# Expert results added straight into the residual rows in DRAM, on one core of a Trainium2 chip

## Chip, cores and metric

The kernel runs on one core of one Trainium2 chip. The metric is the device time of one execution in microseconds (us); less is better. Before the change three timed runs took 1742.33, 1748.67 and 1754.18 us.

## What is computed

The input is 16 sequences of 512 rows (tokens) with 128 numbers each. Four layers follow one another, and the third kind of layer, the mixture of experts, occurs twice:

```
x = time_mix_and_channel_mix(x)        # recurrent mixing, then a small feed-forward net
x = x + experts(normalize(x))          # first time
x = x + linear_attention(normalize(x))
x = x + experts(normalize(x))          # second time

# experts, for each row h = normalize(x):
probs = softmax(h @ router_w.T)                    # 8 experts
take the two largest; their probs are the gates    # the other six have gate 0
out = sum over the two experts e of gate_e *
      ((gelu(h @ wg_e.T + bg_e) * (h @ w1_e.T + b1_e)) @ w2_e.T + b2_e)    # hidden width 512
```

## The kernel before

**Stages.** `program` (L1385) calls one function for each stage, and a stage ends for all engines together: `setup`, `time_mix`, `channel_mix`, `experts` (first), `attention`, `experts` (second), `finish`. The residual rows x of all 8192 tokens stay in SBUF for the whole program (`m.X`, 128 partitions, 64 tiles of 128 rows). Within a stage each engine runs its own loop, `pipelined` (L64): in step s it runs its parts one after another in the order in which they are written, the part with lag g for item s - g. Items are sequences (16), or expert tiles (39). Semaphores order the engines; nothing reorders an engine's own list.

**Routing** (`Route`, L600 to 869) rides in `channel_mix` and in `attention`. It normalizes the updated rows, finds the two best experts and the gates of each token (`rank`, `place`), counts a slot for each row in the list of its expert, and GpSimd sends each normalized row twice, once to each expert's list in DRAM (`send`, L653, indirect DMAs of 128 rows, eight for a sequence). A row in the list has 130 numbers: 128 values, its token's number and the number of its first expert. The gates stay in SBUF (`m.gates`, L753 and L754). `fill_tails` (L860, queue of SyncE) writes 512 filler rows into a spare area and behind each expert's list; a filler row's token number is out of bounds.

**Experts** (L872). 39 tiles of 512 rows, each of one expert. For each tile SyncE loads the weights (512 KB up, 320 KB down), the biases and the rows; TensorE transposes the rows; ScalarE and GpSimd split weights into a high and a low part (`low`, L945, on GpSimd); TensorE forms gate and up products in four chunks (`up`, L976, three matmuls of 512 columns each); ScalarE applies gelu (L1026), VectorE multiplies (`hidden`, L1049); TensorE multiplies down (`down`, L997); VectorE adds the second bias (`bias`, L1059, writes `yt`); GpSimd scatters the 512 result rows with four indirect DMAs (`store`, L952) into `ys`, which has two places for each token, one for its first and one for its second expert. Which place it is VectorE works out in `places` (L1063 and L1068): token number, plus 8192 where this tile's expert isn't the token's first.

The order of the parts around the change: TensorE `transpose` (lag 1), `up` chunks 0 and 1 (lag 2), `down` (lag 3), `up` chunks 2 and 3 (lag 2). VectorE `x_low` (1), `places` (2), `hidden` 0 and 1 (2), `bias` (3), `hidden` 2 and 3 (2). GpSimd `low` (1), `store` (3). `places` of tile i waits until the four scatters of tile i - 2, which used the same buffer, have landed (L1067); the same wait stands in `bias` (L1057). `up` chunk 2 of tile i waits for `hidden` chunk 0 of the same tile (L983).

**Combining.** `combine_parts` (L1073) gives `attention` and `finish` the same two parts. SyncE fetches for each sequence both sets of results, 256 KB each, from `ys`; VectorE adds gate times result to the residual, eight instructions on 128x128 (L1095), with a wait for itself between the first four and the last four. In `attention` this is the VectorE part with lag 2, ahead of `stats`. `finish` (L1361) does nothing else and then stores each sequence to `out`.

**Attention** (L1104), one sequence for a step: VectorE's parts in order are `denominator` (lag 6), `normalize` (3), `route.place` (8), `outputs` (6), `route.normalize` (7), `softplus` (5), `add` (2), `stats` and `aggregate` (2), `route.rank` (7), `update` (6), `matrices` (5), `route.stats` (6). GpSimd's are `route.rstd` (7), `route.send` (8), `rstd` (2).

## Time before, and how its profile is read

| | us |
|---|---|
| median of three timed runs | 1748.67 |
| lowest and highest | 1742.33, 1754.18 |
| span of the profiled execution, first to last instruction | 1743.7 |
| its stages, from the trace: to the first experts | 0 to 490 |
| first experts (39 tiles) | 490 to 909 |
| attention | 909 to 1266 |
| second experts (39 tiles) | 1266 to 1685 |
| finish | 1686 to 1743.7 |

The profiled execution has no time of its own beside its span. The median of the timed runs is 5.0 us above the span.

How to read it: PE is TensorE, PEld its weight loads, DVE VectorE, ACT ScalarE, POOL GpSimd, SP SyncE; a name with q (SPq) is that engine's sequencer issuing DMAs. L952 is line 952 of the kernel before. "x4" counts merged instructions. "[2.94 <-DMA ...]" is idle time of the engine just ahead of the instruction and what ended it. PEclk is the granted TensorE clock as a share of full speed (1.00 is 2.4 GHz, 0.50 is 1.2 GHz). Waits are put down to the releaser that came last by the trace.

### The profile page before, as it was taken

The page shows a single profiled execution, that of the slowest core. Times are in us where ns is not written, and L with a number is a line of the kernel's source. Part 1 is how long each engine was busy: PE and PEld are TensorE (multiplying, and loading weights), DVE is VectorE, ACT ScalarE, POOL GpSimd, SP SyncE. Part 2 cuts the span into 40 slices and gives each one's busy share as a digit, 9 for nine tenths or more (in the row PEclk, how much of TensorE's full clock was granted, in tenths as well). Part 3 has the DMA queues.
Part 4 walks back from the last instruction along what each step waited for, and adds up shares of the span by engine and source line. Part 5 has one row for each costly group of instructions (what it writes and reads, how often), then busy time and mean ns, then how long its engine had stood idle before and what let it go on. Part 6 is the DMA issues. An engine that isn't in the chain of part 4 may idle for free. (4 is left out here: it accounts for less than half of the span.)

```text
span 1743.7 us, 29049 instructions
## 1 busy us (share of the span) xinstructions
PE 1389.5 (80%) x7752; PEld 1108.5 (64%) x7752; DVE 1058.7 (61%) x3083; ACT 767.6 (44%) x1148; POOL 918.9 (53%) x823
## 2 busy tenths in 40 slices
PE   3666488888559999999956888888489999999930
PEld 2334366776458888888843565656368888888830
DVE  5999667777534555554535688785445545545536
ACT  4565365555134443443325666664043443443300
POOL 4665226666645666666641246454545666565620
PEclk9788799999679999999987899896589999999975
DMA  4000001111144444444312112100244444444327
GB/s 133 1 0 0 6 9 36 36 35 35 67 152 127 138 141 126 133 144 131 124 40 59 39 49 72 56 31 32 86 152 128 131 143 126 127 145 130 110 72 226
DMA packets 117167, 153.71 MB, mean 88 GB/s; under 512 B 27014, under 2 KB 76188, under 8 KB 117106
## 3 DMA queue, kind: packets, MB, share of 16 engines
q1 hardware_dynamic: 98498, 117.99, 22.6%
q0 software_dynamic: 18176, 33.88, 5.6%
q10 hardware_dynamic: 432, 1.13, 0.2%
q8 instruction: 26, 0.43, 0.1%
q14 instruction: 35, 0.29, 0.1%
HBM read 110.11 MB, written 46.47 MB: 90 GB/s over the span
## 5 line engine op out<-in xcount | busy, mean ns | idle before, releaser
L952 POOL DMA_INDIRECT expert_results<-experts_y_tm,experts_places x312 | 305.0, 977 | 311.1 <-DVE experts_y_tm L1059 235.7
L1026 ACT ACTIVATE experts_gelu<-bank,experts_b_bg 128x512 f32<-128x512 f32 x312 | 214.4, 688 | 459.8 <-PE bank L974 455.9
L997 PEld LDWEIGHTS bank<-experts_w_down,experts_hidden 128*128 128x128 f32 x2496 | 290.4, 192 | 9.5 <-issue 2.7
L997 PE MATMUL bank<-experts_w_down,experts_hidden 128*128 128x128 f32 x2496 | 291.2, 275 | 1.9 <-issue 1.9
L1049 DVE SCALAR_TENSOR_TENSOR experts_hidden<-bank,experts_b_bg,experts_gelu 128x512 f32<-128x512 f32 x312 | 226.4, 745 | 102.1 <-ACT experts_gelu L1026 97.1
L972 PE MATMUL bank<-experts_x_high,experts_w_up_high 128*128 128x512 f32 x624 | 263.5, 422 | 23.4 <-DVE experts_hidden L1049 23.1
L973 PE MATMUL bank<-experts_x_low,experts_w_up_high 128*128 128x512 f32 x624 | 248.6, 398 | 0.0
L974 PE MATMUL bank<-experts_x_high,experts_w_up_low 128*128 128x512 f32 x624 | 248.3, 398 | 0.0
L945 POOL TENSOR_TENSOR experts_w_up_low<-experts_w_up,experts_w_up_high 128x1024 fp32r<-128x1024 f32 x78 | 185.4, 2377 | 35.3 <-ACT experts_w_up_high L1016 34.7
L1068 DVE TENSOR_TENSOR experts_places<-experts_to_second,experts_token_first 128x4 uint32<-128x4 f32 x78 | 59.4, 762 | 216.6 <-DMA expert_results<-experts_y_tm,experts_places 216.4
L659 POOL DMA_INDIRECT expert_rows_in<-cmix_r_normed,cmix_slot_lists x128 | 129.5, 1012 | 72.8 <-DVE cmix_slot_lists L761 36.5
L659 POOL DMA_INDIRECT expert_rows_in<-attn_r_normed,attn_slot_lists x128 | 124.3, 971 | 70.4 <-issue 36.2
L972 PEld LDWEIGHTS bank<-experts_x_high,experts_w_up_high 128*128 128x128 f32 x624 | 118.7, 190 | 58.7 <-DVE experts_hidden L1049 36.9
L974 PEld LDWEIGHTS bank<-experts_x_high,experts_w_up_low 128*128 128x128 f32 x624 | 118.5, 190 | 29.1
L973 PEld LDWEIGHTS bank<-experts_x_low,experts_w_up_high 128*128 128x128 f32 x624 | 119.1, 191 | 21.6
L1016 ACT ACTIVATE experts_w_up_high<-experts_w_up 128x1024 fp32r<-128x1024 f32 x78 | 82.7, 1061 | 51.0 <-DMA experts_w_up<-in_moe_up 49.5
L1302 PE MATMUL bank<-attn_x_fm,attention_weights 128*128 128x512 f32 x128 | 70.7, 686 | 29.1 <-ACT attn_x_fm L1244 19.5
L966 PE MATMUL bank<-constants,experts_x_tm 128*128 128x128 f32 x312 | 48.7, 280 | 48.4 <-DMA experts_x_tm<-expert_rows_in 44.7
L1037 DVE COPY experts_token_first<-experts_x_tm 128x8 f32<-128x8 f32 x78 | 18.9, 242 | 102.1 <-ACT experts_x_high L1010 102.1
L966 PEld LDWEIGHTS bank<-constants,experts_x_tm 128*128 128x128 f32 x312 | 39.8, 144 | 59.7 <-DMA experts_x_tm<-expert_rows_in 47.0
L568 PE MATMUL bank<-cmix_x_mixed,mix_weights 128*128 128x512 f32 x128 | 67.1, 655 | 5.0 <-DVE cmix_x_mixed L490 3.1
L1302 PEld LDWEIGHTS bank<-attn_x_fm,attention_weights 128*128 128x128 f32 x128 | 24.0, 209 | 73.8 <-ACT attn_hidden_qk L1261 29.8
(274 smaller groups left out, 2510.5 us busy)
## 6 DMA issues: line engine op xcount, KB each, us to landing
experts_w_up<-in_moe_up SPq DMA_DIRECT2D x78, 512.0 KB, 4.5
experts_w_down<-in_moe_down SPq DMA_DIRECT2D x78, 320.0 KB, 2.9
experts_x_tm<-expert_rows_in SPq DMA_DIRECT2D x78, 260.0 KB, 3.9
attn_y_rows<-expert_results SPq DMA_DIRECT2D x32, 256.0 KB
fin_y_rows<-expert_results SPq DMA_DIRECT2D x32, 256.0 KB, 3.1
expert_results<-experts_y_tm,experts_places POOLq DMA_INDIRECT x312, 3.4
expert_rows_in<-filler_rows SPq DMA_DIRECT2D x18, 260.0 KB, 2.6
residual<-in_x SPq DMA_DIRECT2D x16, 256.0 KB, 2.9
```

The source lines that it names most:

```text
L659: pool.indirect_dma_start(self.xs, bass.IndirectOffsetOnAxis(ap=self.idx[b][:, k, j:j + 1], axis=0), self.nt[b][:, j, :], None).then_inc(s ...
L945: pool.tensor_tensor(wl[b][:], w[b][:], wh[b][:], ALU.subtract).then_inc(wl_ready, 1)
L952: pool.indirect_dma_start(ys, bass.IndirectOffsetOnAxis(ap=ids[b][:, j:j + 1], axis=0), yt[b][:, j, :], None, bounds_check=2 * TOKENS - 1, ...
L966: last = pe.transpose(psT[:, j * P:(j + 1) * P], xt[b][:, j, 0:P], m.ident)
L972: pe.matmul(out, lh, rh, start=True, stop=False)
L973: pe.matmul(out, lh, rl, start=False, stop=False)
L974: return pe.matmul(out, ll, rh, start=False, stop=True)
L997: last = pe.matmul(psY[b][:, j * P:(j + 1) * P], hd[b][:, c, j * P:(j + 1) * P], wd[b][:, c * P:(c + 1) * P], start=c == 0, stop=c == HID - 1)
L1016: act.activation(wh[b][:], w[b][:], ACT.Copy).then_inc(wh_ready, 1)
L1026: act.activation(gl[c % 2][:], psG[c % 2][:], ACT.Gelu, bias=bu[b][:, HID + c:HID + c + 1]).then_inc(gelu_done, 1)
L1049: dve.scalar_tensor_tensor(hd[b][:, c, :], psU[c % 2][:], bu[b][:, c:c + 1], gl[c % 2][:], ALU.add, ALU.mult).then_inc(h_ready, 1)
L1302: pe.matmul(psH[c % 2][:], w, xf[b][:], start=True, stop=True).then_inc(up_done, 1)
```

## The change

- Rows in the experts' lists have 132 numbers: both gates travel with the row. Filler rows name 512 dump rows behind the residual rows, one each, and have gates of 0.
- `channel_mix` also stores the updated residual rows to a DRAM tensor `res` (16 DMAs of 256 KB on SyncE's queue).
- The experts' `places` picks the row's gate and converts the token number; `bias` writes `yb`, and a second VectorE instruction multiplies it by the gate into `yt`. The four scatters add into `res` (the DMA reads the row, adds, writes). Since two tiles can hold the same token, the scatters of a tile are issued only when those of the tile before have landed.
- `attention` loads the residual rows of a sequence with one DMA (256 KB) instead of fetching two and adding; it stores its updated rows to `out`. The second experts stage adds into `out`.
- `finish` and `combine_parts` are gone. The spare area's fill stands behind the wait in `fill_tails`.

The diff, cut to its core:

```diff
@@ channel_mix, SyncE
+            pipelined(sp, SEQS, (3, store_x(sp, m, res, x_updated, stored)))
             route.fill_tails(sp)
+            sp.wait_ge(stored, SEQS * 16)
+def store_x(sp, m, res, x_updated, stored):
+    def part(i, b, h):
+        sp.wait_ge(x_updated, i + 1)
+        sp.dma_start(rows_of(res, i), tiles(m.X, i)).then_inc(stored, 16)
+    return part
@@ Route
-            g = tiles(m.gates, i)
-            dve.tensor_copy(g[:, :, 0], self.inv[:])
-            dve.tensor_tensor(g[:, :, 1], self.ex[:, :, E], self.inv[:], ALU.mult)
+            dve.tensor_copy(self.nt[b][:, :, R_GATE], self.inv[:])
+            dve.tensor_tensor(self.nt[b][:, :, R_GATE + 1], self.ex[:, :, E], self.inv[:], ALU.mult)
     def begin(self, dve):
+        dve.tensor_copy(self.m.filler[:, :, R_TOKEN], self.m.const[:, C_DUMP:C_DUMP + T4])
     def fill_tails(self, sp):
+        sp.wait_ge(self.step, SEQS * self.STEPS + 1)
         rows = self.xs[DUMMY:DUMMY + ROWS, :].rearrange("(p r) d -> p (r d)", p=P)
         sp.dma_start(rows, self.m.filler[:].rearrange("p r d -> p (r d)")).then_inc(self.filled, 16)
-        sp.wait_ge(self.step, SEQS * self.STEPS + 1)
@@ experts, GpSimd store
                 pool.wait_ge(ids_ready, i * 2 + 2)
+                if b == 1:
+                    pool.wait_ge(y_out[0], h * (T4 * 16) + T4 * 16)
+                elif past(h, 1):
+                    pool.wait_ge(y_out[1], h * (T4 * 16))
                 for j in range(T4):
-                    pool.indirect_dma_start(ys, bass.IndirectOffsetOnAxis(ap=ids[b][:, j:j + 1], axis=0), yt[b][:, j, :], None,
-                                            bounds_check=2 * TOKENS - 1, oob_is_err=False).then_inc(y_out[b], 16)
+                    pool.indirect_dma_start(res, bass.IndirectOffsetOnAxis(ap=ids[b][:, j:j + 1], axis=0), yt[b][:, j, :], None,
+                                            compute_op=ALU.add).then_inc(y_out[b], 16)
@@ experts, VectorE bias and places
-                dve.tensor_tensor(yt[b][:], psY[b][:].rearrange("p (j c) -> p j c", c=P), b2, ALU.add).then_inc(y_ready, 1)
+                dve.tensor_tensor(yb[:], psY[b][:].rearrange("p (j c) -> p j c", c=P), b2, ALU.add).then_inc(y_biased, 1)
+                dve.wait_ge(y_biased, i + 1)
+                dve.tensor_tensor(yt[b][:], yb[:], gt[b][:].unsqueeze(2).to_broadcast([P, T4, P]), ALU.mult).then_inc(y_ready, 1)
-                dve.tensor_scalar(to[:], mt[b][:, :, 1], ..., float(TOKENS), ALU.not_equal, ALU.mult).then_inc(ids_ready, 1)
+                for k, is_mine in enumerate((ALU.is_equal, ALU.not_equal)):
+                    last = dve.scalar_tensor_tensor(go[:, k, :], first, mine, mt[b][:, :, R_GATE - P + k], is_mine, ALU.mult)
+                last.then_inc(ids_ready, 1)
                 dve.wait_ge(ids_ready, i * 2 + 1)
                 if past(h, 1):
                     dve.wait_ge(y_out[b], h * (T4 * 16))
-                dve.tensor_tensor(ids[b][:], to[:], mt[b][:, :, 0], ALU.add).then_inc(ids_ready, 1)
+                dve.tensor_tensor(gt[b][:], go[:, 0, :], go[:, 1, :], ALU.add)
+                dve.tensor_copy(ids[b][:], mt[b][:, :, R_TOKEN - P]).then_inc(ids_ready, 1)
@@ attention
-            pipelined(sp, SEQS, (0, fetch(sp)))
+            def load(i, b, h):
+                if past(h, 1):
+                    sp.wait_ge(x_in[b], h * 16)
+                sp.dma_start(tiles(m.X, i), rows_of(res, i)).then_inc(x_in[b], 16)
+            pipelined(sp, SEQS, (0, load), (7, store_x(sp, m, out, x_updated, stored)))
-                      (7, route.normalize(dve)), (5, softplus), (2, add(dve)), (2, stats), (2, aggregate),
+                      (7, route.normalize(dve)), (5, softplus), (2, stats), (2, aggregate),
@@ program
-        experts(nc, m, xs, ys, moe_up, moe_b, moe_down, "experts2")
-        finish(nc, m, ys, out)
+        experts(nc, m, xs, out, moe_up, moe_b, moe_down, "experts2")
```

The waits of `load_down` (L934) and `down` (L994) for `y_ready` now name `y_biased`.

## Rows read from the trace of the kernel before

**Rows 1.** Busy time in stretches (TensorE, weight loads, VectorE, ScalarE, GpSimd; clock; DMA share; GB/s).

```profile
262.00:480.00 218.00, 174.67 (x1087) 141.38 (x1085) 156.55 (x721) 101.29 (x179) 145.43 (x153) 0.88 0.13 42
...
610.00:700.00 90.00, 87.65 (x537) 75.96 (x536) 45.73 (x81) 36.69 (x54) 55.62 (x44) 1.00 0.43 133
...
1684.00:1744.00 60.00, 0.00 (x0) 0.00 (x0) 36.46 (x128) 0.00 (x0) 0.00 (x0) 0.50 0.72 210
```

**Rows 2.** Who waited for whom, 520 to 880 us: total us, times, longest.

```profile
DVE experts_places L1068 <- DMA expert_results<-experts_y_tm,experts_places: 106.2, 36, 4.5
POOL expert_results L952 <- DVE experts_y_tm L1059: 102.5, 35, 3.6
...
PE bank L972 <- DVE experts_hidden L1049: 11.4, 34, 2.2
```

**Rows 3.** Timeline of one expert tile (start us, us, engine, line, operation, [idle before]).

```profile
626.26 0.68 DVE L1059 TENSOR_TENSOR experts_y_tm<-bank,experts_w_down 128x512 f32<-128x512 f32 x1
...
627.91 0.99 POOL L952 DMA_INDIRECT expert_results<-experts_y_tm,experts_places  x1 [2.92 <-DVE experts_y_tm L1059]
...
631.77 0.97 POOL L952 DMA_INDIRECT expert_results<-experts_y_tm,experts_places  x1 [0.30 <-issue]
...
631.88 3.73 PE L997 MATMUL bank<-experts_w_down,experts_hidden 128*128 128x128 f32 x32
632.75 2.38 POOL L945 TENSOR_TENSOR experts_w_up_low<-experts_w_up,experts_w_up_high 128x1024 fp32r<-128x1024 f32 x1
634.39 0.77 DVE L1068 TENSOR_TENSOR experts_places<-experts_to_second,experts_token_first 128x4 uint32<-128x4 f32 x1 [2.94 <-DMA expert_results<-experts_y_tm,experts_places]
635.08 1.40 DVE L1049 SCALAR_TENSOR_TENSOR experts_hidden<-bank,experts_b_bg,experts_gelu 128x512 f32<-128x512 f32 x2
...
635.88 0.50 PE L972 MATMUL bank<-experts_x_high,experts_w_up_high 128*128 128x512 f32 x1 [0.27 <-DVE experts_hidden L1049]
...
636.40 0.67 DVE L1059 TENSOR_TENSOR experts_y_tm<-bank,experts_w_down 128x512 f32<-128x512 f32 x1
```

**Rows 4.** Instructions of one tile name: duration in ns, min/median/max.

```profile
L1068 DVE TENSOR_TENSOR experts_places<-experts_to_second,experts_token_first x78: 161/820/1199, 501.3 to 1665.4; 128x4 uint32<-128x4 f32 x78
L952 POOL DMA_INDIRECT expert_results<-experts_y_tm,experts_places x312: 970/972/1012, 516.0 to 1679.8; - x156
...
DMA to landing us min/median/max: 2.1/3.4/4.7
```

**Rows 5.** Groups by line and form: busy us, mean ns, idle before.

```profile
L317 DVE TENSOR_TENSOR tmix_y_fm<-tmix_y_fm,tmix_one_over_den 128x512 f32<-128x512 f32 x16 | 11.2, 703 | 0.1
...
L659 POOL DMA_INDIRECT expert_rows_in<-attn_r_normed,attn_slot_lists x128 | 124.3, 971 | 70.4 <-issue 36.2 <-DVE attn_slot_lists L761 34.2
```

**Rows 6.** DMA issues, KB each, median us to landing.

```profile
experts_b_bg<-in_moe_b SPq DMA_DIRECT2D x78, 4.0 KB, 3.0
```

**Rows 7.** Timeline from the last scatters into the last stage.

```profile
1679.77 0.97 POOL L952 DMA_INDIRECT expert_results<-experts_y_tm,experts_places  x1 [0.30 <-issue]
1685.89 7.07 SPq L1085 DMA_DIRECT2D fin_y_rows<-expert_results  x6
```

**Rows 8.** Timeline of VectorE in attention, one step.

```profile
1062.66 0.75 DVE L1219 SCALAR_TENSOR_TENSOR attn_out_fm<-bank,attn_z,attn_g_fm 128x512 f32<-128x512 f32 x1
...
1066.35 1.13 DVE L1095 SCALAR_TENSOR_TENSOR residual<-attn_y_rows,gates,residual 128x128 f32 x4
1067.63 1.14 DVE L1095 SCALAR_TENSOR_TENSOR residual<-attn_y_rows,gates,residual 128x128 f32 x4 [0.15 <-DVE residual L1095]
1068.91 0.87 DVE L1170 BATCH_NORM_STATS2 attn_stats<-residual 128x6 f32 x4
...
1079.30 0.75 DVE L1219 SCALAR_TENSOR_TENSOR attn_out_fm<-bank,attn_z,attn_g_fm 128x512 f32<-128x512 f32 x1
```

**Rows 9.** Busy time in stretches of attention, columns as in Rows 1.

```profile
1062.00:1079.00 17.00, 14.81 (x82) 10.08 (x82) 15.19 (x71) 11.43 (x16) 9.80 (x10) 1.00 0.20 62
1079.00:1096.00 17.00, 15.64 (x71) 10.68 (x71) 12.45 (x52) 10.70 (x14) 8.80 (x9) 0.80 0.19 62
```

More of the change, by code:

```diff
@@ L103, in __init__ @@
         self.ones = sb("ones", [P, P])
-        self.gates = sb("gates", [P, TILES, 2])
         self.carry = sb("next_slot", [P, E])
@@ L887, in experts @@
         xt = [sb(f"x_tm{b}", [P, T4, ROWW]) for b in range(2)]
-        mt = [sb(f"token_first{b}", [P, T4, 2]) for b in range(2)]
-        to = sb("to_second", [P, T4])
+        mt = [sb(f"token_first_gates{b}", [P, T4, ROWW - P]) for b in range(2)]
+        go = sb("gate_if_chosen", [P, 2, T4])
+        gt = [sb(f"gate{b}", [P, T4]) for b in range(2)]
         ids = [sb(f"places{b}", [P, T4], U32) for b in range(2)]
@@ L993, in down @@
                 if past(i, 2):
[L994 removed]
+                    pe.wait_ge(y_biased, i - 1)
                 for j in range(T4):
@@ L1067, in places, with attention @@
                     dve.wait_ge(y_out[b], h * (T4 * 16))
[L1068 removed]
+                dve.tensor_tensor(gt[b][:], go[:, 0, :], go[:, 1, :], ALU.add)
+                dve.tensor_copy(ids[b][:], mt[b][:, :, R_TOKEN - P]).then_inc(ids_ready, 1)
             pipelined(dve, XTILES, (1, x_low), (2, places), (2, hidden((0, 1))), (3, bias), (2, hidden((2, 3))))
[L1073 to L1104 removed]
+def attention(nc, m, res, xs, out):
     ctx, sb, sem = phase(nc, "attn")
     with ctx:
[L1109 removed]
+        x_in = [sem(f"x_in{b}") for b in range(2)]
+        stored = sem("stored")
         st = [sb(f"stats{b}", [P, T4, 6]) for b in range(2)]
@@ L1358, in _ @@
                       (6, project), (5, product), (5, sums))
[L1361 to L1382 removed]
 def program(nc, x, vecs, consts, wa, wb, wr, rows, moe_up, moe_b, moe_down, out):
     xs = nc.dram_tensor("expert_rows_in", [DUMMY + ROWS, ROWW], FP32, kind="Internal").ap()
[L1387 removed]
+    res = nc.dram_tensor("residual_rows", [RES_ROWS, P], FP32, kind="Internal").ap()
     with ExitStack() as ctx:
@@ L1392, in program @@
             time_mix(nc, m, x, XP)
-            channel_mix(nc, m, XP, xs)
-        experts(nc, m, xs, ys, moe_up, moe_b, moe_down, "experts1")
-        attention(nc, m, ys, xs)
-        experts(nc, m, xs, ys, moe_up, moe_b, moe_down, "experts2")
-        finish(nc, m, ys, out)
+            channel_mix(nc, m, XP, xs, res)
+        experts(nc, m, xs, res, moe_up, moe_b, moe_down, "experts1")
+        attention(nc, m, res, xs, out)
+        experts(nc, m, xs, out, moe_up, moe_b, moe_down, "experts2")
 def constants():
```

87 lines of the change are left out of this document (24 added, 63 removed).

## The prediction

> **What bounds the kernel now.** I read the stretches by stage first. In the experts stages TensorE is busy 87.65 of 90 us at full clock, which looks like a TensorE bound [rows 1]; the last stage has only VectorE and DMA in it. Then the waits: in 360 us of the first experts stage TensorE waits 34 times for `hidden` (L1049), and VectorE waits 36 times, 106.2 us in all, for the scatters to land before `places` (L1068) [rows 2]. So I followed one tile by its timeline [rows 3]. The reader is to see a closed loop between VectorE and GpSimd in it:
>
> - `bias` 626.26 to 626.94; GpSimd's first scatter starts at 627.91, 0.97 us later;
> - four scatters, 627.91 to 632.74: 0.97 each with 0.30 between;
> - `low` (L945) follows at once on GpSimd, 632.75 to 635.13;
> - the scatters have landed at 634.39, when `places` starts, but it ends only at 635.16, with `low`. Alone it takes 161 ns, its median is 820 [rows 4]: a VectorE instruction with two SBUF operands stands still until GpSimd's ends;
> - `hidden` 0 and 1, 635.08 to 636.48, and `bias` of the next tile at 636.40.
>
> That is 636.40 - 626.26 = 10.14 us, all of it one chain: 0.68 + 0.97 + 4.83 + 2.39 + about 1.3. TensorE finished `down` at 635.61 and waited 0.27 us for `hidden` [rows 3]. So the period of a tile is the loop's, and TensorE needs 10.14 - 0.27 = 9.87 us of it. What is added to this loop is added to the time 76 times (38 periods in each of two stages); what runs beside it costs nothing. The landing is not in the loop by 820 - 161 = 0.66 us.
>
> **What the change removes.** `finish`: the last scatter is issued at 1679.77 and takes some 2.4 to land, the first fetch starts at 1685.89, and the span ends at 1743.7 [rows 7]. Nothing takes its place, so the end comes at about 1684: -60 us, nearly certain.
>
> In attention two blocks of four instructions and a self-wait go, 1066.35 to 1068.91: 2.56 us of VectorE's step, 16 times, 41 us at most [rows 8]. From the first `outputs` to the next there are 16.64 us without a wait of VectorE in them: it is the bound of that step. But the gain stops at the next limit. In the same step TensorE is busy 14.81 us, and GpSimd has 9.80 us of work between two of its waits; with about 0.9 us for each hand-over and VectorE's work between them that chain is some 14.5 us. I take 15.0, so 1.6 us for a step. Where the clock is lower VectorE has slack already (12.45 busy of 17 at 0.80 [rows 9]) and nothing is won. About nine of 16 steps are of the first kind: 14 us; while the pipeline fills, two or three adds stand on the path: 6 us. Together -20, bounds 0 and -41. The load of 256 KB replaces two of 256 KB and is no later. Its stores (16, on SyncE's queue, between loads that run several steps ahead) are waited for by nothing but the end of the stage.
>
> **What it adds outside the experts.** In `channel_mix` 16 stores of 256 KB at a DMA share of 0.13 [rows 1], which hide behind VectorE's and TensorE's work; without that cover 16 times some 3 us. The gates' two instructions only change their target. The spare fill moved behind the wait makes nine fills in a row in place of eight, one SyncE issue of about 1 us; GpSimd's last eight scatters, 10 us, cover it. Rows of 132 in place of 130 numbers: nothing. Taken as 0, bounds 0 and +5.
>
> **What it adds to the loop of a tile.**
>
> 1. The multiplication by the gate, 128x512 with both operands in SBUF: 703 ns for its like [rows 5]; with the self-wait between it and the bias 0.74 us. GpSimd is idle then, waiting for it, so no port holds it up. It is between `bias` and the scatters: all of it in the loop.
> 2. `places`: the two selecting instructions stand ahead of the wait for the landing, in 2.94 us of idle time [rows 3]: free. Behind it the addition takes the place of the old one, and ends with `low`; the conversion follows it: +0.10 us. Sum of 1 and 2: 0.84 us, well known.
> 3. The issue of four adding scatters. A plain one takes 0.97 us, with or without the bounds check (972 and 971 ns [rows 4, 5]), so dropping the check gives nothing. No row shows an adding one. Below: 0, the same instruction with a flag. Above: it must describe two reads and a write for each row in place of one and one; if all of the 0.97 us is writing such lists, +0.97. I take +0.15 each, near the plain row, as all rows are of 128 rows and don't part fixed from growing cost: +0.60 for four.
> 4. The landing. The add must read DRAM before it writes. A scatter lands in 2.1 us at best, a small load from DRAM takes 3.0 [rows 4, 6], so the landing is later by 0 to 3.0 us. 0.66 us are hidden under `low`. I take 0.9 later, 0.25 exposed; with 3.0 it is 2.3.
> 5. The wait for the scatters of the tile before: `places` has already waited for their landing half a loop earlier on VectorE, so GpSimd finds it fulfilled. 0. Filler rows that were dropped now move: 3584 of 19968 rows in a stage, in the same four DMAs.
>
> Together 0.84 + 0.60 + 0.25 = 1.69 us for a tile, 10.14 to 11.83, times 76 = +128 us. TensorE's 9.87 us are well below that.
>
> At term 3 the Trainium skill can be weighed. In "Collectives: The Full Stack", part 3, it says that an add in the DMA is slow not by its arithmetic but because each piece needs two read descriptors where a copy needs one. No row here shows an adding DMA. By that rule, with the read list as what sets the issue, it is the upper end of term 3, the second rival below.
>
> **Sum.** The loop and the stages are read from an execution with a span of 1743.7 us; the median of the timed runs is 5.0 above it, and I count from the median. 1748.7 - 60 - 20 + 0 + 128 = 1797 us. The gains pay for 80 / 76 = 1.05 us of loop growth; 0.84 is certain, so the answer hangs on terms 3 and 4.
>
> **Rivals.**
>
> - *The adding scatter costs like a plain one* (terms 3 and 4 zero). Loop +0.84, +64 us, and attention gives 20 to 25: 1748.7 - 60 - 23 + 64 = 1730. For it: all scatters in the trace take the same 0.97 us whatever their rows and targets, and 0.66 us of slack under `low`. Against it: each DMA has to read before it writes. It is faster by 1% only while the loop grows by less than 0.87 us ((83 - 17) / 76).
> - *Issue doubles* (term 3 at its upper end). 4 x 0.97 + 0.84 + 0.25 = 5.0 us for a tile, +380: 2049. The slower side: it decides from 0.05 us per scatter on. Against it: 0.97 us for 128 rows would then have no fixed part.
> - *The clock drops.* A loop of 11.8 leaves TensorE idle 17% of the time. Stages in which it is as idle have a granted clock of 0.80 to 1.00, and 0.88 over `channel_mix`, while the experts stage, 97% busy, has 1.00 [rows 1, 9]. At 0.92, 16% of the time is at the low level (1.2 GHz), where a tile needs 2 x 9.87 = 19.7 us. Rate 0.84 / 11.8 + 0.16 / 19.7 = 1 / 12.6, so 0.8 us more for a tile, +61: 1858. Against it: the idle time is one short gap in a tile, and in the experts stage no dip is seen at all.
> - *Attention gives nothing* and the scatter is plain: another limit takes its place at once (TensorE at 14.81 to 15.64 of 17 us). 1748.7 - 60 + 64 = 1753. It would also be the outcome if the adds weren't on its path.
>
> **How the numbers follow.** Forecast (1797, own range 1766 to 1840) 0.42; plain-cost scatter 0.32, of which 0.20 are below -1% (1731) and 0.12 within it; issue doubles 0.09; clock drops 0.09; attention gives nothing 0.08. About 1%, 17 us, is what a measurement can tell from no change. Faster 0.20, same 0.12 + 0.08 = 0.20, slower 0.42 + 0.09 + 0.09 = 0.60. Predicted: 1797. The range goes from 1716, attention at twice what I take with a plain scatter, to 1925: an issue longer by 0.4 each, with the landing as taken, is (0.84 + 1.6 + 0.3) x 76 = 208, so 1877, and 48 more are for either the clock or a later landing (0.6 us a tile). It leaves out the doubled issue.
>
> **What would show each step right or wrong.** Right: the page ends with an experts stage, its last scatters at the end of the chain. The distance from one `bias` to the next is 11 to 12.5 us (10.1 now), made of 0.7 us more between `bias` and the first scatter, scatters of 1.0 to 1.3 us, and `places` ending behind `low`. TensorE's wait for `hidden` grows from 0.27 to some 2 us a tile, and its busy share in the stage falls to 80 to 90%. Attention is 335 to 340 us in place of 356. Wrong: scatters at 0.97 us and `places` still ending with `low` (then 1730); scatters near 2 us; a granted clock under 0.97 in the experts stage; VectorE's waits for landing above 4 us, which would put the landing, not the issue, at the head of the loop.

## The result and the profile after

| | before | after |
|---|---|---|
| median, us | 1748.0 (1742.33 to 1754.18, 4 runs) | 1917.72 (1908.08 to 1923.54, 4 runs) |
| ratio, 95% interval | | 1.0977 [1.0932, 1.1021] |
| span of the profiled execution, us | 1743.7 | 1914.0 |
| mean granted clock | 0.893 | 0.866 |

The change makes the kernel slower by 9.8%. The forecast was 1797 us, slower by 2.8%: the sign is right, the time is inside the range (1716 to 1925), and the size is off by 121 us.

The stages moved like this (time from one stage's first work to the next one's, before and after): up to the first experts 490.5 to 491.7 us, first experts 419.1 to 538.4, attention 356.5 to 346.5, second experts 419.8 to 537.4, and the stage that combined at the end (57.8) is gone. 1.2 + 119.3 - 10.0 + 117.6 - 57.8 = 170.3 us, which is the difference of the spans (1914.0 - 1743.7).

The page after, in its two rows of scatters and the row of the queue that GpSimd fills:

```profile
L960 POOL DMA_INDIRECT residual_rows<-experts_y_tm,experts_places x156 | 242.7, 1556 | 184.5 <-DVE experts_y_tm L1069 137.3
L960 POOL DMA_INDIRECT out<-experts_y_tm,experts_places x156 | 241.7, 1550 | 184.5 <-DVE experts_y_tm L1069 137.3
```

```profile
q0 software_dynamic: 53120, 37.79, 14.1%
```

An adding scatter occupies GpSimd for 1.556 us where the plain one took 0.972 [rows 4]. One tile after, by its timeline, VectorE first and then GpSimd:

```profile
633.68 0.68 DVE L1067 TENSOR_TENSOR experts_y_biased<-bank,experts_w_down 128x512 f32<-128x512 f32 x1
634.39 0.69 DVE L1069 TENSOR_TENSOR experts_y_tm<-experts_y_biased,experts_gate 128x512 f32<-128x512 f32 x1
...
638.66 0.34 DVE L1076 SCALAR_TENSOR_TENSOR experts_gate_if_chosen<-xperts_token_first_gates,tile_first 128x4 f32<-128x4 f32 x2
645.10 0.51 DVE L1081 TENSOR_TENSOR experts_gate<-experts_gate_if_chosen 128x4 f32<-128x4 f32 x1 [6.10 <-DMA residual_rows<-experts_y_tm,experts_places]
645.54 0.15 DVE L1082 CAST experts_places<-xperts_token_first_gates 128x4 uint32<-128x4 f32 x1
645.61 1.40 DVE L1057 SCALAR_TENSOR_TENSOR experts_hidden<-bank,experts_b_bg,experts_gelu 128x512 f32<-128x512 f32 x2
646.93 0.68 DVE L1067 TENSOR_TENSOR experts_y_biased<-bank,experts_w_down 128x512 f32<-128x512 f32 x1
...
636.08 1.56 POOL L960 DMA_INDIRECT residual_rows<-experts_y_tm,experts_places  x1 [3.74 <-DVE experts_y_tm L1069]
...
641.66 1.56 POOL L960 DMA_INDIRECT residual_rows<-experts_y_tm,experts_places  x1 [0.30 <-issue]
642.65 2.93 POOL L948 TENSOR_TENSOR experts_w_up_low<-experts_w_up,experts_w_up_high 128x1024 fp32r<-128x1024 f32 x1
```

It is the loop of [rows 3], piece for piece, 646.93 - 633.68 = 13.25 us long. The table has the medians of the tiles of the first experts stage, in us:

| piece of the loop | before | after | grown |
|---|---|---|---|
| `bias` to the end of what is scattered | 0.67 | 1.40 | +0.73 |
| to the first scatter | 0.96 | 0.98 | +0.02 |
| four scatters | 4.83 | 7.14 | +2.31 |
| end of the last scatter to the end of `low` | 2.39 | 2.37 | -0.02 |
| gate or places end after `low` | 0.03 | 0.03 | 0 |
| to the next `bias` | 1.24 | 1.31 | +0.07 |
| tile | 10.13 | 13.24 | +3.11 |

The pitch of the scatters is 1.86 us, 1.56 of issue and the same 0.30 between two as before. 76 x 3.11 = 236 us, the 119 + 118 of the two stages.

A trap in reading this: the row of `gate` says that 6.10 us of idle ended with a DMA, and the list of waits of 520 to 880 us puts it among the largest:

```profile
DVE experts_gate L1081 <- DMA residual_rows<-experts_y_tm,experts_places: 135.3, 27, 6.1
POOL residual_rows L960 <- DVE experts_y_tm L1069: 96.6, 26, 3.7
...
PE bank L980 <- DVE experts_hidden L1057: 61.0, 27, 3.4
```

So the landing seems to set the loop. But `gate`, two operands in SBUF, starts at 645.10 and stands until `low` is over (642.65 + 2.93 = 645.58); it takes 161 ns at best and 584 in the median, so some 0.42 us of slack are left. TensorE's wait for `hidden` is 2.3 us a tile in the mean (61.0 / 27) and between 0.7 and 3.4, and its busy share is 84%; the clock is 0.90 in place of 1.00:

```profile
600.00:1000.00 400.00, 335.06 (x1828) 286.13 (x1827) 173.39 (x362) 126.37 (x182) 259.52 (x151) 0.90 0.49 101
```

### The profile page after: what moved, and what is told of

It is laid out like the page before. It is cut to its first block and busy times, and to the rows that moved or that the text cites. A ratio compares the mean times of both kernels' runs of the same rounds, so it can differ in the third digit from the quotient of the medians.

```text
span 1914.0 us, 28382 instructions
## 1 busy us (share of the span) xinstructions
PE 1472.4 (77%) x7752; PEld 1168.8 (61%) x7752; DVE 1032.8 (54%) x3063; ACT 767.9 (40%) x1148; POOL 1098.6 (57%) x822
## 3 DMA queue, kind: packets, MB, share of 16 engines
q0 software_dynamic: 53120, 37.79, 14.1%
## 5 line engine op out<-in xcount | busy, mean ns | idle before, releaser
L980 PE MATMUL bank<-experts_x_high,experts_w_up_high 128*128 128x512 f32 x624 | 296.8, 476 | 165.8 <-DVE experts_hidden L1057 165.8
L960 POOL DMA_INDIRECT residual_rows<-experts_y_tm,experts_places x156 | 242.7, 1556 | 184.5 <-DVE experts_y_tm L1069 137.3
L960 POOL DMA_INDIRECT out<-experts_y_tm,experts_places x156 | 241.7, 1550 | 184.5 <-DVE experts_y_tm L1069 137.3
L981 PE MATMUL bank<-experts_x_low,experts_w_up_high 128*128 128x512 f32 x624 | 280.5, 450 | 0.0
L982 PE MATMUL bank<-experts_x_high,experts_w_up_low 128*128 128x512 f32 x624 | 280.3, 449 | 0.0
L948 POOL TENSOR_TENSOR experts_w_up_low<-experts_w_up,experts_w_up_high 128x1024 fp32r<-128x1024 f32 x78 | 225.2, 2887 | 33.4 <-ACT experts_w_up_high L1024 33.4
L1081 DVE TENSOR_TENSOR experts_gate<-experts_gate_if_chosen 128x4 f32<-128x4 f32 x78 | 43.3, 555 | 370.6 <-DMA residual_rows<-experts_y_tm,experts_places 186.6
L982 PEld LDWEIGHTS bank<-experts_x_high,experts_w_up_low 128*128 128x128 f32 x624 | 138.1, 221 | 35.6
L981 PEld LDWEIGHTS bank<-experts_x_low,experts_w_up_high 128*128 128x128 f32 x624 | 138.6, 222 | 27.5
L1045 DVE COPY xperts_token_first_gates<-experts_x_tm 128x16 f32<-128x16 f32 x78 | 22.2, 285 | 101.2 <-ACT experts_x_high L1018 101.2
```

Source lines behind the costliest of these rows:

```text
L948: pool.tensor_tensor(wl[b][:], w[b][:], wh[b][:], ALU.subtract).then_inc(wl_ready, 1)
L960: pool.indirect_dma_start(res, bass.IndirectOffsetOnAxis(ap=ids[b][:, j:j + 1], axis=0), yt[b][:, j, :], None, compute_op=ALU.add).then_in ...
L980: pe.matmul(out, lh, rh, start=True, stop=False)
L981: pe.matmul(out, lh, rl, start=False, stop=False)
L982: return pe.matmul(out, ll, rh, start=False, stop=True)
```

## The experiments

The theory after the result: the issue of the adding scatters, 0.58 us longer, four of them in the loop, is 2.31 of the 3.11 us; the multiplication is 0.73, the conversion 0.07, and landing, clock and the added wait nothing. The times are medians. The kernel before, run beside the first four experiments, took 1741.9 us (14 runs), so that the kernel after stands at 1.0977 x 1741.9 = 1912 us in their company; beside the later ones the kernel before took 1741.6 us (order of `places`, `low` on VectorE), 1744.8 (64 rows) and 1746.5 (ScalarE, second target).

### Plain scatters in the kernel after

```diff
-                    pool.indirect_dma_start(res, bass.IndirectOffsetOnAxis(ap=ids[b][:, j:j + 1], axis=0), yt[b][:, j, :], None,
-                                            compute_op=ALU.add).then_inc(y_out[b], 16)
+                    pool.indirect_dma_start(res, bass.IndirectOffsetOnAxis(ap=ids[b][:, j:j + 1], axis=0), yt[b][:, j, :], None).then_inc(y_out[b], 16)
```

> The kernel after with the adding taken off its scatters: they write the same 512-byte rows to the same places, but replace the residual instead of adding to it (so the results of the two experts of a token are not summed; that part is left out). Theory (the issue of an adding scatter, 1.56 us on GpSimd where a plain one takes 0.97, sets the loop): each issue is 0.97 us again, the four 4.83 us and not 7.14, a tile 13.24 - 2.31 = 10.93 us, and the time 1917.7 - 76 x 2.31 = 1742 us. Rival 1 (the later landing is what the loop waits for, the issue would stay): the period falls by the difference of the landings, at most 1.0 us, so not under 12.2 us and 1842 us. Rival 2 (the destination, rows of the residual instead of rows of a result tensor, makes the issue long): 1.56 us stays and so does 1917.

Measured: 1731.3 us (1731.0 to 1734.4), 0.9934 [0.9895, 0.9974] of before.

```profile
L960 POOL DMA_INDIRECT residual_rows<-experts_y_tm,experts_places x156 | 150.4, 964 | 186.3 <-DVE experts_y_tm L1068 148.7
```

The issue is 0.964 us again, the tile 10.90 us (four scatters 4.78, all other pieces as after). Both rivals fall: the new destination has no part in it, and the landing isn't behind the 2.31 us. One argument of the call is worth 181 us. It also says what the rest of the change would be by itself: 0.7% less time than before.

### Adding scatters in the kernel before

```diff
+            for k in range(2 * SEQS):
+                sp.dma_start(ys[k * SEQ:(k + 1) * SEQ, :].rearrange("(p r) d -> p (r d)", p=P), m.zeros[:]).then_inc(route.filled, 16)
...
-                                            bounds_check=2 * TOKENS - 1, oob_is_err=False).then_inc(y_out[b], 16)
+                                            bounds_check=2 * TOKENS - 1, oob_is_err=False, compute_op=ALU.add).then_inc(y_out[b], 16)
```

> The kernel before with adding scatters into its own result rows, which SyncE fills with zeros once ahead of the first experts (in the second experts stage the results of the first are still in the rows and are added to: the values of the second layer differ there); the multiplication by gates, the stages that combine and everything else are as before. Theory (+0.58 us per issue, four in a tile, all in the loop): a tile 10.13 + 2.31 = 12.44 us, 76 of them +176 us, 1924 us. Rival 1 (the issue is long only beside the multiplication or the wait for the previous tile, which the kernel after has added): 0.97 us stays and the time is within 1% of before, 1748 us. Rival 2 (landing an adding row later, 1.0 us of which 0.66 are slack): a tile 10.5 us, 1774 us.

Measured: 1914.4 us (1911.4 to 1917.8), 1.0964 [1.0930, 1.0998].

```profile
641.24 1.56 POOL L954 DMA_INDIRECT expert_results<-experts_y_tm,experts_places  x1 [2.89 <-DVE experts_y_tm L1061]
...
646.82 1.56 POOL L954 DMA_INDIRECT expert_results<-experts_y_tm,experts_places  x1 [0.30 <-issue]
...
653.67 1.56 POOL L954 DMA_INDIRECT expert_results<-experts_y_tm,experts_places  x1 [2.91 <-DVE experts_y_tm L1061]
```

653.67 - 641.24 = 12.43 us for a tile, 12.44 expected. The same argument alone, with nothing else of the change, costs 172 us, and needs neither the multiplication nor the wait for the previous tile.

### The multiplication left out

```diff
-                dve.tensor_tensor(yb[:], psY[b][:].rearrange("p (j c) -> p j c", c=P), b2, ALU.add).then_inc(y_biased, 1)
-                dve.wait_ge(y_biased, i + 1)
-                dve.tensor_tensor(yt[b][:], yb[:], gt[b][:].unsqueeze(2).to_broadcast([P, T4, P]), ALU.mult).then_inc(y_ready, 1)
+                dve.tensor_tensor(yt[b][:], psY[b][:].rearrange("p (j c) -> p j c", c=P), b2, ALU.add).then_inc(y_ready, 1)
```

> The kernel after without the multiplication by the gates (that part is left out: unweighted results are added); bias writes the tile that is scattered. Theory (the multiplication stands in the chain of a tile with its full 0.73 us): a tile 12.5 us, and the time 1917.7 - 76 x 0.73 = 1862 us. Rival (the chain runs through the landing or through GpSimd alone, and the multiplication is beside it): over 1900 us, with the 0.73 us back as a wait for something else.

Measured: 1855.3 us (1850.8 to 1859.6), 1.0631 [1.0592, 1.0670]; a tile 12.50 to 12.53. The whole 0.73 us was in the loop (1912 - 1855 = 57 us, 55 expected).

### Attention without the adds, in the kernel before

```diff
-                dve.wait_ge(combined, 2 * i + 2)
...
-                      (7, route.normalize(dve)), (5, softplus), (2, add(dve)), (2, stats), (2, aggregate),
+                      (7, route.normalize(dve)), (5, softplus), (2, stats), (2, aggregate),
...
-            pipelined(sp, SEQS, (0, fetch(sp)))
```

> The kernel before whose attention stage neither fetches nor adds the first experts' results (that part of the residual is left out there; the last stage still adds the second's). Theory (the 2.56 us of adds in each step are mostly not the limit: other waits end the step): about -10 us as between the two traces, 1738 us. Rival 1 (the forecast's: nine of 16 steps gain 1.6 us and the head 6): -20 us, 1728 us. Rival 2 (VectorE is the bound in every step): -41 us, 1707 us. Rival 3 (the loads and stores that the kernel after has put into this stage took part of the gain away): clearly more than 10 us here, with the attention stage under 346 us.

Measured: 1735.6 us (1730.4 to 1742.6, 10 runs), 0.9964 [0.9938, 0.9991]: 6 us, at most 11. Most of the other 35 of the 41 us stay in VectorE's waits: its busy time in the stage falls from 249 to 213 us, and its idle time grows from 107 to 131. The two rows of waits for TensorE in the attention stage, in the kernel before, then in this one, then in the kernel after:

```profile
DVE attn_logits L714 <- PE bank L797: 22.0, 7, 5.1
DVE residual L1228 <- PE bank L1351: 20.2, 10, 9.0
```

```profile
DVE attn_logits L714 <- PE bank L797: 41.2, 16, 5.1
DVE residual L1226 <- PE bank L1348: 23.7, 14, 9.1
```

```profile
DVE attn_logits L719 <- PE bank L801: 42.3, 16, 5.1
DVE residual L1209 <- PE bank L1338: 24.6, 14, 11.5
```

In the kernel before VectorE waits for the router's logits in 7 of 16 steps; without the adds in all 16. TensorE is the next limit (busy 264 of the 300 us from 940 to 1240 in this run), and it is much nearer than 1.6 us. Only the 6 us of the medians are sure as the adds' worth. By the traces the stage takes 343 us here and 346.5 in the kernel after, against 356.5 before; but the same stage takes 349 us in the kernel before with only the experts' order changed, so single traces of it differ by 7 us, and they can't tell the adds from the new loads and stores.

### The loop cut: gate and places first in VectorE's turn

```diff
+                dve.wait_ge(ids_ready, i * 2 + 2)
                 dve.tensor_tensor(yt[b][:], yb[:], gt[b][:].unsqueeze(2).to_broadcast([P, T4, P]), ALU.mult).then_inc(y_ready, 1)
...
-            pipelined(dve, XTILES, (1, x_low), (2, places), (2, hidden((0, 1))), (3, bias), (2, hidden((2, 3))))
+            pipelined(dve, XTILES, (3, places), (1, x_low), (2, hidden((0, 1))), (3, bias), (2, hidden((2, 3))))
```

> The kernel after with one change of order on VectorE: the gate and the places of a tile are computed at the start of the turn in which it is scattered, by when the transfers that they wait for have long landed, and no longer right ahead of `hidden`. Theory (the 13.24 us are a loop through both engines: bias, product, four scatters, landing and `low`, gate, hidden, next bias; cut at the gate, what is left is each engine's own work): GpSimd's own is 7.14 + 2.38 + at least 0.3 = 9.8, TensorE's 9.87, so a tile falls to 10.0 to 10.5 us, and the time to 1917.7 - 76 x 2.9 = 1697 us (1680 to 1715), below before. Rival 1 (the adding scatters are a cost of GpSimd's time as such, not of the loop): the wait for `low` moves to x_low and a tile stays above 12.5 us, over 1860 us. Rival 2 (the landing is behind it): nothing gained, 1917 us.

Measured: 1752.9 us (1749.9 to 1756.5, 10 runs), 1.0072 [1.0041, 1.0103]. 159 of the 170 us (1912 to 1742) are back, so the issue cost what it did because it stood in the loop; but the forecast was 1697. The trace has a tile of 11.1 us, and the reason in one row:

```profile
710.56 0.69 DVE L1067 TENSOR_TENSOR experts_y_biased<-bank,experts_w_down 128x512 f32<-128x512 f32 x1 [2.80 <-PE bank L1005]
711.37 2.85 DVE L1070 TENSOR_TENSOR experts_y_tm<-experts_y_biased,experts_gate 128x512 f32<-128x512 f32 x1
...
710.69 2.97 POOL L948 TENSOR_TENSOR experts_w_up_low<-experts_w_up,experts_w_up_high 128x1024 fp32r<-128x1024 f32 x1
715.19 1.56 POOL L960 DMA_INDIRECT residual_rows<-experts_y_tm,experts_places  x1 [1.53 <-DVE experts_y_tm L1070]
```

The multiplication now falls beside `low`, and takes 2.85 us where it takes 0.69 alone. It outlasts `low` by 0.56 us, and the next scatter starts 0.97 after it: 7.14 + 2.42 + 0.56 + 0.97 = 11.1. One tile shows that this is still a closed loop: the first scatter of the 16th tile of the first stage starts 0.7 us late, for a reason that stays open (last section), one distance from bias to bias is then 11.8 us, the next 11.1 again, and nothing is caught up.

### The same cut in the kernel before

> The kernel before with the same change of order. Theory (the loop through VectorE and GpSimd is 0.27 us longer than TensorE's own 9.87 us): a tile 9.87 us, -20 us, about 1722 us. Rival 1 (TensorE was the bound all the time, its waits a matter of order): within 1% of before, 1742 us. Rival 2 (`hidden` then waits for something that `places` covered, or x_low, now behind `places`, comes late): slower than before.

Measured: 1699.2 us (1695.0 to 1699.4), 0.9758 [0.9709, 0.9806], twice the expected gain.

```profile
705.81 0.69 DVE L1059 TENSOR_TENSOR experts_y_tm<-bank,experts_w_down 128x512 f32<-128x512 f32 x1 [2.81 <-PE bank L997]
...
715.43 0.69 DVE L1059 TENSOR_TENSOR experts_y_tm<-bank,experts_w_down 128x512 f32<-128x512 f32 x1 [2.81 <-PE bank L997]
```

```profile
L1068 DVE TENSOR_TENSOR experts_places<-experts_to_second,experts_token_first x78: 161/164/165, 507.6 to 1620.2; 128x4 uint32<-128x4 f32 x78
```

```profile
600.00:700.00 100.00, 100.00 (x620) 87.84 (x619) 51.24 (x94) 44.37 (x64) 64.74 (x52) 1.00 0.46 140
```

A tile is 9.62 us and TensorE is busy without a gap (100.00 of 100 us), so 9.62, not 9.87, is its own need; in the loop it lost another 0.25 besides the wait of [rows 3]. And `places`, away from `low`, takes 161 to 165 ns in all 78 tiles: that it stood there with `low` is shown.

### `low` on VectorE as well

Both kernels have `places` first, as in the two experiments above; the cut is against those.

```diff
-            pipelined(pool, XTILES, (1, low), (3, store))
+            pipelined(pool, XTILES, (3, store))
...
-            pipelined(dve, XTILES, (3, places), (1, x_low), (2, hidden((0, 1))), (3, bias), (2, hidden((2, 3))))
+            pipelined(dve, XTILES, (3, places), (1, x_low), (1, low), (2, hidden((0, 1))), (3, bias), (2, hidden((2, 3))))
```

> The kernel of the changed order (gates and places first, adding scatters), with `low` too moved from GpSimd to VectorE, so that GpSimd only scatters, 7.44 us of a tile. Theory (GpSimd's 9.8 us and TensorE's 9.87 are then no longer side by side, and no VectorE instruction stands beside `low`): TensorE alone is the bound, a tile 9.87 to 10.0 us, 76 x 0.2 to 0.5 us under the kernel with `low` on GpSimd: 1665 to 1685 us. Rival (VectorE gets too much: 6.3 us of work and 1 to 2.4 us of `low` on top, in order ahead of `hidden`): as the other or slower, over 1700 us.

> The kernel before with both changes of order (places first, `low` on VectorE). Theory (TensorE's 9.87 us is the floor of a tile): the same as with places first alone, 1722 us within 10. Rival (VectorE's order puts `low` ahead of `hidden` and stalls TensorE): slower than with places first alone by over 15 us.

Measured: 1773.2 us (1760.8 to 1781.6), 1.0199 [1.0131, 1.0266], with adding scatters, and 1703.9 (1702.2 to 1708.9), 0.9781 [0.9733, 0.9830], with plain ones. The second is level with `places` first alone (1699.2), as expected, though both lie some 20 us below the 1722 that was written. The first is a miss by 88 us and more. Its tiles take 9.6 us at the start, the first four of the first stage and twelve of the second, and then (but for the last two) 10.0 to 12.7, with medians of 11.6 and 11.3 over the two stages. Its trace names a limit that I had put at nothing, the wait for the tile before; here is a tile of 11.2 us:

```profile
707.41 1.56 POOL L954 DMA_INDIRECT residual_rows<-experts_y_tm,experts_places  x1 [0.30 <-issue]
712.71 1.55 POOL L954 DMA_INDIRECT residual_rows<-experts_y_tm,experts_places  x1 [3.74 <-DMA residual_rows<-experts_y_tm,experts_places]
```

### A second target for the odd tiles

Two causes were open for the missing gains, the multiplication beside `low` and the wait for the previous tile's landing. Here the second goes, without a race, in the kernel with places first and in the one with `low` on VectorE:

```diff
-                if b == 1:
-                    pool.wait_ge(y_out[0], h * (T4 * 16) + T4 * 16)
-                elif past(h, 1):
-                    pool.wait_ge(y_out[1], h * (T4 * 16))
...
-                    pool.indirect_dma_start(res, bass.IndirectOffsetOnAxis(ap=ids[b][:, j:j + 1], axis=0), yt[b][:, j, :], None,
+                    pool.indirect_dma_start(res if b == 0 else alt, bass.IndirectOffsetOnAxis(ap=ids[b][:, j:j + 1], axis=0), yt[b][:, j, :], None,
```

> The kernel after with gate and places first, in which the odd tiles add their rows to a second tensor that nobody reads (their results are left out of the output), so that no tile need wait for the landing of the one before it. Theory (a tile's 11.1 us there hang on the multiplication beside `low`, and the landing is ahead of it): still 11.1 us, 1753 us. Rival (the wait for the previous tile's landing sets it): under 10.5 us, under 1710 us.

> The kernel after with places first and `low` on VectorE, again with a second tensor for the rows of the odd tiles (their results are left out of the output) and no wait for the previous tile's landing. Theory (a tile's 11.2 us there are 7.44 of issues + 3.0 from the end of the last issue to its landing + 0.8 to the next issue): without that wait a tile falls to TensorE's 9.62 us or to at most 10.0, from 1773 to 1655 to 1685 us. Rival (VectorE's order, with `low` ahead of `hidden`, is what stalls TensorE): it stays over 1750 us.

Measured, one run each beside 1746.5 us of before: 1746.7 us, a tile 11.0 us, and 1633.1 us, a tile 9.6. So with `low` on GpSimd the wait is worth nothing and the multiplication sets the 11.1 us; with `low` on VectorE the wait was all of it, 140 us, and without it TensorE is the bound at 9.6 us, though four adding scatters take 7.4 of GpSimd. (The odd tiles also write to other rows than the even ones here, so a landing that is slow because two tiles share rows isn't told apart from the wait itself.) The results of different experts for one token go to the same row, so the kernel can't do without that wait.

### The multiplication on ScalarE

This is the changed kernel with `places` first, and with VectorE's multiplication replaced by `weigh` on ScalarE, between its first two gelus of a tile and the last two:

```diff
+            def weigh(i, b, h):
+                act.wait_ge(y_biased, i + 1)
+                act.wait_ge(ids_ready, i * 2 + 2)
+                if past(h, 1):
+                    act.wait_ge(y_out[b], h * (T4 * 16))
+                for j in range(T4):
+                    act.activation(yt[b][:, j, :], yb[:, j, :], ACT.Copy, scale=gt[b][:, j:j + 1]).then_inc(y_ready, 1)
...
-            pipelined(act, XTILES, (1, w_high), (1, x_high), (2, gelu((0, 1))), (2, gelu((2, 3))))
+            pipelined(act, XTILES, (1, w_high), (1, x_high), (2, gelu((0, 1))), (3, weigh), (2, gelu((2, 3))))
```

> The kernel after with gate and places first in VectorE's turn, and with the multiplication by the gates moved from VectorE (one instruction with two SBUF operands, 2.84 us beside `low`, alone 0.69) to ScalarE (four ACTIVATEs of 128x128 with the gate as scale, behind the first two gelus of the turn). Everything is computed. Theory (with places first a tile is 7.14 of scatters + 2.39 of `low` + 0.55 by which the multiplication outlasts it + 1.0 to the next scatter = 11.1 us): the multiplication is done about when `low` ends, and a tile falls to the next limit, the landing of the previous tile, last issue to landing 3.4 + 0.8 to the next issue, with 5.58 from the first issue to the last: 9.8 to 10.3 us, 1753 - 76 x 0.8 to 1.3 = 1654 to 1692 us. Rival 1 (in the other kernel with `low` on VectorE the last scatter landed 4.5 us after its issue, and it is so here too): 5.58 + 4.5 + 0.8 = 10.9 us, 1738 us. Rival 2 (ScalarE delays the gelus and with them `hidden` and TensorE): 1753 us or more.

Measured: 1700.0 us (1696.1 to 1704.4), 0.9743 [0.9703, 0.9783], a tile of 10.3 us.

```profile
705.88 1.56 POOL L960 DMA_INDIRECT residual_rows<-experts_y_tm,experts_places  x1 [0.30 <-issue]
706.88 3.00 POOL L948 TENSOR_TENSOR experts_w_up_low<-experts_w_up,experts_w_up_high 128x1024 fp32r<-128x1024 f32 x1
710.65 1.56 POOL L960 DMA_INDIRECT residual_rows<-experts_y_tm,experts_places  x1 [0.78 <-issue]
...
708.38 1.28 ACT L1043 ACTIVATE experts_y_tm<-experts_y_biased,experts_gate 128x128 f32<-128x128 f32 x4 [4.54 <-DVE experts_y_biased L1077]
```

The theory's band ended at 1692, so it missed that by 8 us, and its two rivals by far more. The four ACTIVATEs pass beside `low` in 1.28 us. GpSimd looks full in a tile: 7.14 of scatters, 2.44 up to the end of `low` and 0.77 up to the next scatter are 10.35 us. But it isn't what sets the 10.3 us, as the 16th tile shows, where the first scatter is late:

```profile
665.62 3.00 POOL L948 TENSOR_TENSOR experts_w_up_low<-experts_w_up,experts_w_up_high 128x1024 fp32r<-128x1024 f32 x1
670.11 1.56 POOL L960 DMA_INDIRECT residual_rows<-experts_y_tm,experts_places  x1 [1.49 <-issue]
...
676.68 2.98 POOL L948 TENSOR_TENSOR experts_w_up_low<-experts_w_up,experts_w_up_high 128x1024 fp32r<-128x1024 f32 x1
679.83 1.56 POOL L960 DMA_INDIRECT residual_rows<-experts_y_tm,experts_places  x1 [0.17 <-issue]
...
669.82 0.50 PE L980 MATMUL bank<-experts_x_high,experts_w_up_high 128*128 128x512 f32 x1 [0.45 <-DVE experts_hidden L1065]
680.12 0.50 PE L980 MATMUL bank<-experts_x_high,experts_w_up_high 128*128 128x512 f32 x1 [0.43 <-DVE experts_hidden L1065]
```

The next scatter follows `low` by only 0.17 us and makes most of the delay good, with 4.14 us from the issue of the last scatter in place of 4.77, and TensorE keeps its pace of 10.30 us. So neither `low` nor the landing holds the scatter at 0.77; the product does, 0.97 to 1.00 us before it in nearly every tile. What is left is a loop through the other three engines: the bias waits for `down` (2.8 us), `weigh` for the bias (4.5), and with it the gelus behind it, `hidden` for the gelu (2.1), and TensorE for `hidden` (0.44). That is the second rival's mechanism, at a fraction of its price. No run moves `weigh` to another place in ScalarE's turn, so what that would give isn't shown. With this the changed kernel takes 2.6% less time than the kernel before, and is level with the reordered kernel before (0.9743 and 0.9758 of it). Both compute everything.

### What an issue is made of

```diff
-                    pool.indirect_dma_start(res, bass.IndirectOffsetOnAxis(ap=ids[b][:, j:j + 1], axis=0), yt[b][:, j, :], None,
+                    pool.indirect_dma_start(res, bass.IndirectOffsetOnAxis(ap=ids[b][0:64, j:j + 1], axis=0), yt[b][0:64, j, :], None,
```

> The kernel after with adding scatters of the upper 64 rows of each tile only (the other half of the results is left out). How an issue's time divides: if the 0.58 us that the adding costs go by the row (a second descriptor per row, written by GpSimd), half of them is left; if they are a fixed cost of an issue, all. From 128 rows: adding 1.56, plain 0.97 us. Theory (by the row): adding minus plain for 64 rows is 0.29 us. Rival (fixed): 0.58 us. The packets of GpSimd's queue should be half as many.

> The same with plain scatters of 64 rows (half of the results is left out, and the rest replaces the residual). It gives the plain issue of 64 rows, from which that of the adding one is taken; by a cost per row that is the whole of it 0.49 us, by a fixed one 0.97 us.

Measured, one run each: 1858.7 and 1703.3 us beside 1744.8 of before. The issues, first adding, then plain, from the two pages:

```profile
L960 POOL DMA_INDIRECT residual_rows<-experts_y_tm,experts_places x156 | 219.0, 1404 | 184.0 <-DVE experts_y_tm L1069 140.7
...
q0 software_dynamic: 33152, 27.56, 9.5%
```

```profile
L960 POOL DMA_INDIRECT residual_rows<-experts_y_tm,experts_places x156 | 140.6, 901 | 186.6 <-DVE experts_y_tm L1068 144.2
...
q0 software_dynamic: 18176, 27.56, 5.1%
```

| issue, ns | 64 rows | 128 rows | a row | what would be left at no rows |
|---|---|---|---|---|
| plain | 901 | 964 | 1.0 | 840 |
| adding | 1404 | 1556 | 2.4 | 1250 |

Neither of the two accounts is right by itself. The adding costs 0.41 us whatever the rows and 1.4 ns a row on top; of the 0.59 us at 128 rows two thirds are fixed. (Two points give a line, not a proof that it is straight.) My expectation on the packets was wrong as well for the plain form: 18176 in both, as with 128 rows, 32 for each of the 568 scatters. The adding form sends 144 a scatter at 128 rows ((53120 - 256 x 32) / 312) and 80 at 64: one a row and 16.

## Why the prediction was right or wrong

- **The loop** of VectorE and GpSimd as what an experts tile is bound by: right. It is there after with the same pieces, and cut it gives back 159 us of the changed kernel and 42 of the one before. TensorE's share of it (9.87) was too high; 9.62 was measured.
- **Finish**: -60 taken, -57.8 measured.
- **Attention**: -20 taken, -10 measured by the traces, -6 by the kernel without the adds. The mechanism was right and the next limit was put too far away: TensorE at 14.81 of 17 us [rows 9] was read as room for 1.6 us, but VectorE waited for it at the logits in 7 of 16 steps already, and in all 16 without the adds.
- **Terms 1 and 2**: 0.84 taken, 0.73 + 0.07 = 0.80 measured.
- **Term 3 is the step that failed**: +0.15 us an issue taken, +0.58 measured, +2.31 for a tile in place of +0.60. Its bounds (0 and 0.97) held; the choice near the lower end, because that row was nearest, did not. The 1.71 us that are missing here are 130 us, more than the whole error; the other misses take 9 of it back. Nothing in the trace could have set the value, so a middle value between the bounds, or a wider share for the upper one, was what the rows allowed: at +0.48 the forecast would have been 1897.
- **Term 4**: 0.25 taken as exposed, 0 measured, because `low` is pushed back by the issues too. The landing, counted from the last issue's start, is 3.44 us in the timeline shown, 2.62 before [rows 3] (over all scatters the median is 3.4 us in both); 0.9 later was taken and 0.82 came, of which 0.58 are the issue itself.
- **Term 5**: 0, right here, and only here: in the kernel with `low` on VectorE the same wait costs 140 us.
- **The plain-cost rival** (1730) got its test: with plain scatters in the changed kernel the time is 1731.3. **Issue doubles**: the growth was 60%, not 100%. **The clock drops**: it does, to 0.90, and costs nothing: stretches of one tile's length have a granted clock of 0.74 to 1.00 between 600 and 865 us, TensorE still waits for `hidden` in every tile (0.7 to 3.4 us), and the tiles take 13.2 to 13.3 us all the same, but for one of 13.96 with a late scatter. The kernel with the loop cut has TensorE 88% busy and a clock of 1.00.
- **The signs of being wrong**: two of them came and didn't mean what they were to mean. The granted clock fell under 0.97, at no cost, and VectorE's wait for the landing reached 6.1 us, though the landing isn't at the head of the loop. The one that spoke was the scatter, 1.56 us against 1.0 to 1.3, and with it the tile, 13.24 against 11 to 12.5. Attention took 346.5 us against 335 to 340.
- **The lower end of the range** doesn't come out of its own words: 1748.7 - 60 - 40 + 64 = 1713, not 1716. Nothing hangs on it.

The Trainium skill, "Collectives: The Full Stack", part 3, section "The bandwidth ceiling: the fold count and why AG ≠ RS ≠ AR", says that an add emits two read descriptors a piece where a copy emits one. The runs agree in direction (4.5 times the packets, 2.4 ns a row against 1.0); that the packets are those descriptors isn't shown. They put most of the growth at 128 rows in a part that doesn't depend on the rows, and what that part is stays open.

## What to carry to other kernels

Before a flag goes onto a DMA that GpSimd issues, find out in which loop the issue stands: 0.58 us an issue were 176 us here, and an order of VectorE's turn that takes the wait for the landing out of the loop was worth nearly all of it. When the cost of a new form is shown by no row, bound it, put the forecast between the bounds and not beside the nearest row, and measure that one instruction first. A combining stage that is removed pays for very little per tile: 58 us, and at most 10 in attention, are 0.9 us for each of 76 tiles. And when an engine looks full, see what a disturbance does: a delay that is passed on in full lies in the loop, one that is made good does not.

## What the runs showed of the hardware

- An adding scatter of 128 rows of 512 bytes keeps GpSimd for 1.556 us (1.547 to 1.622), a plain one for 0.964 here and 0.972 before; the shortest landing is 3.2 us in the kernel after, 2.7 in the kernel before with adding scatters, and 2.1 with plain ones; the median is 3.4 in all three.
- With adding scatters, in 2 of 36 tiles, the first scatter starts 0.72 us late (1.70 in place of 0.98), in the kernels with and without the multiplication; with plain ones in none of 36. In the first stage of the kernel after it is the 16th and the 30th tile. The tile then takes 13.96 us in place of 13.24 in the kernel after, and the usual 10.3 with the multiplication on ScalarE. What it is stays open.
- A VectorE instruction with both operands in SBUF stands until GpSimd's subtraction ends: the multiplication 0.69 us alone, 2.85 beside `low`; `places` 0.16 and 0.82; four ACTIVATEs on the same data pass in 1.28. The Trainium skill, "SBUF — State Buffer", section "Who interferes with whom", says that VectorE's two-SBUF-input instructions contend with GpSimd instructions that read SBUF and that ScalarE waits for nobody; by that rule, the traces agree.
- The reverse was seen too: a scatter that starts while a VectorE instruction with both operands in SBUF is running lasts longer. With `low` on VectorE and plain scatters, `low` (1.22 us) has 0.81 us left when a scatter starts, and that scatter takes 1.66 us in place of 0.98. With adding scatters it is the multiplication that has 0.42 us left, and the scatter takes 1.85 in place of 1.56; in the kernel with two targets `low` has 0.21 left, and it takes 1.63. A scatter that had started before isn't lengthened: 1.55 us in the row at 701.53, 0.20 before `low`. In all three the excess is what was left less some 0.13 us (an estimate from these rows).

```profile
702.19 0.98 POOL L946 DMA_INDIRECT expert_results<-experts_y_tm,experts_places  x1 [0.30 <-issue]
703.48 1.66 POOL L946 DMA_INDIRECT expert_results<-experts_y_tm,experts_places  x1 [0.30 <-issue]
...
703.07 1.22 DVE L1038 TENSOR_TENSOR experts_w_up_low<-experts_w_up,experts_w_up_high 128x1024 fp32r<-128x1024 f32 x1
```

```profile
701.53 1.55 POOL L954 DMA_INDIRECT residual_rows<-experts_y_tm,experts_places  x1 [3.68 <-DMA residual_rows<-experts_y_tm,experts_places]
...
705.25 1.85 POOL L954 DMA_INDIRECT residual_rows<-experts_y_tm,experts_places  x1 [0.30 <-issue]
...
701.73 1.22 DVE L1046 TENSOR_TENSOR experts_w_up_low<-experts_w_up,experts_w_up_high 128x1024 fp32r<-128x1024 f32 x1
...
704.98 0.69 DVE L1070 TENSOR_TENSOR experts_y_tm<-experts_y_biased,experts_gate 128x512 f32<-128x512 f32 x1
```
